# Second layer of a two-layer graph network: the edge projection is laid into the gather's ring slot, and an adding gather brings k and v

**Profiler page.** One profiled execution on the slowest core, in us unless ns is written; L12 is line 12 of the kernel. 1 busy time (PEld: TensorE's weight loads), 2 busy tenths in 40 slices (PEclk: granted clock), 3 DMA queues, 4 the chain that ended last, 5 costly groups with the idle time before them and its releaser, 6 DMA issues.

```text
span 2679.6 us, 42801 instructions
## 1 busy us (share of the span) xinstructions
PE 1791.4 (67%) x10667; PEld 1622.0 (61%) x10669; DVE 1181.6 (44%) x1642; ACT 894.9 (33%) x2327; POOL 1682.9 (63%) x1730
## 2 busy tenths in 40 slices
PE   0466666666666666658877777767777767407998
PEld 0466666666666566654766666666666666307996
DVE  6511111111111111114665565565565555598995
ACT  1444444444444444435111111110110111107885
POOL 3677777777777777752777777777777777301000
PEclk9666655555655655669655655565565666558999
DMA  3322222222222222212565665656656656417882
GB/s 78 94 72 74 73 74 73 72 75 78 72 74 73 73 72 76 74 44 83 167 170 165 174 172 163 172 165 170 172 167 171 171 162 172 133 36 244 256 258 96
DMA packets 310730, 332.39 MB, mean 124 GB/s; under 512 B 50899, under 2 KB 254972, under 8 KB 310714
## 3 DMA queue, kind: packets, MB, share of 16 engines
q0 software_dynamic: 67456, 165.54, 22.9%
q1 hardware_dynamic: 132682, 110.42, 14.0%
q10 hardware_dynamic: 110576, 56.24, 7.0%
HBM read 253.88 MB, written 79.36 MB: 124 GB/s over the span
## 4 chain that ended last, share of the span: by engine, by line
POOL 56%; issue 24%; PE 11%; DVE 5%; DMA 2%; ACT 2%; POOLq 0%; SPq 0%; DVEq 0%; ACTq 0%
POOL arena L599 28%; POOL arena L588 27%; PE acc L1362 7%; DVE arena L644 1%; DVE arena L918 1%; PE acc L1270 1%; DVE arena L877 1%; DMA arena<-h_d,arena 1%; PE acc L1389 0%; ACT arena L1013 0%; POOL arena L577 0%; POOL arena L613 0%; DVE arena L901 0%; DVE arena L910 0%; PE acc L1269 0%
## 5 line engine op out<-in xcount | busy, mean ns | idle before, releaser
L588 POOL DMA_INDIRECT arena<-h_d,arena x832 | 844.4, 1015 | 288.8 <-issue 264.8
L599 POOL DMA_INDIRECT arena<-kv_d,arena x832 | 800.8, 962 | 315.3 <-issue 253.0
L1228 PE MATMUL acc<-arena 128*128 128x128 f32 x1664 | 386.3, 426 | 230.8 <-ACT arena L1013 230.4
L1320 PE MATMUL acc<-we_s,arena 32*128 32x128 f32 x1664 | 377.8, 413 | 224.1 <-DVE arena L858 223.6
L1228 PEld LDWEIGHTS acc<-arena 128*128 128x128 f32 x1664 | 358.9, 327 | 237.4 <-issue 236.0
L1320 PEld LDWEIGHTS acc<-we_s,arena 32*128 32x128 f32 x1664 | 345.8, 311 | 249.0 <-DVE arena L858 247.1
L1013 ACT ACTIVATE arena<-arena 128x128 f32<-128x128 f32 x832 | 254.2, 387 | 591.9 <-DMA arena<-h_d,arena 591.6
L858 DVE TENSOR_TENSOR arena<-arena,acc 128x1024 f32<-128x1024 f32 x208 | 244.7, 1217 | 417.8 <-issue 315.9
L750 DVE COPY arena<-src_e 128x8 int32 (+1 forms) x104 | 18.3, 176 | 917.0 <-ACT arena L1013 917.0
L1108 ACT ACTIVATE arena<-acc 128x512 bf16<-128x512 bf16 x208 | 112.9, 594 | 917.5 <-issue 466.1
L1225 PEld LDWEIGHTS acc<-ones,arena 128*128 128x128 f32 x1664 | 307.3, 284 | 39.2 <-issue 39.2
(11 more groups left out here) (240 smaller groups left out, 1350.2 us busy)
## 6 DMA issues: line engine op xcount, KB each, us to landing
v_d<-arena ACTq DMA_DIRECT2D x104, 512.0 KB
arena<-v_d SPq DMA_DIRECT2D x104, 512.0 KB, 4.4
arena<-h_d,arena POOLq DMA_INDIRECT x832
arena<-kv_d,arena POOLq DMA_INDIRECT x832
arena<-attr_d SPq DMA_DIRECT2D x832, 16.0 KB
arena<-in_edge_attr SPq DMA_DIRECT2D x100, 128.0 KB, 2.5
attr_d<-arena SPq DMA_DIRECT2D x100, 128.0 KB
kv_d<-arena SPq DMA_DIRECT2D x6, 512.0 KB, 2.9
```

What stands on the lines that cost most here:

```text
L588: pool.indirect_dma_start(out=h_src[:, k, m, :], out_offset=None, in_=h_d, in_offset=bass.IndirectOffsetOnAxis(ap=src_ring[:, k, m:m + 1], ...
L599: pool.indirect_dma_start(out=kv_src[:, k, m, :, :].rearrange("p t f -> p (t f)"), out_offset=None, in_=kv_d, in_offset=bass.IndirectOffse ...
L1228: ins = T_.matmul(acc[:, bass.ds(b * P, P)], hot0[:, k, m, :], h_wgt[:, k, m, :], start=False, stop=True, skip_group_check=True)
L1320: ins = T_.matmul(bank(4 + j)[:, m * F:(m + 1) * F], attr_g[:, k, HALF * j + m, :], we_s[:, :], start=True, stop=True)
```

**Starting point.**

| what | before |
|---|---|
| median of 3 runs | 2689.09 us (2680.49 to 2698.2) |
| span of the profiled execution | 2679.6 us |
| busy over the span: GpSimd (POOL) | 1682.9 us, 63% |
| TensorE (PE) | 1791.4 us, 67% |
| VectorE (DVE) | 1181.6 us, 44% |
| ScalarE (ACT) | 894.9 us, 33% |
| second layer's gathers (L599), busy | 800.8 us in 832 |
| the chain that ended last, share of L599 | 28% |

**Computes.**

```
e  = edge_attr @ We                       # (edges, 32) @ (32, 128)
kj = k[src] + e ;  vj = v[src] + e
alpha = sum over a head of q[dst] * kj / sqrt(32)
alpha = segment softmax of alpha over dst
agg   = segment_sum(vj * alpha, dst)
out   = agg + x @ Wskip + bskip           # then two gelu layers, a residual
```

**Modification.** ScalarE now copies the edge projection of group g + 2 from PSUM into both halves (k and v) of its slot in `kv_src`, once the slot's former v rows have been sent out and its k rows multiplied. The gather then adds its rows to what lies in the slot (`compute_op=ALU.add`), and waits for that copy. VectorE no longer adds, and multiplies straight from `kv_src`; the v rows are sent from there too, after the gather has landed. TensorE projects the edges two groups ahead, and the attributes' loads wait for its projection in place of VectorE's add. The buffer `kv_edge` is unused; its room stays. What is left out below only renames semaphores and their start counts.

```diff
@@ -189,7 +189,7 @@
 
         src_ring1 = carve(4 * G, i32, fresh=True).rearrange("p (k s) -> p k s", k=4)
         kv_src = carve(4 * G * 2 * F).rearrange("p (k s t f) -> p k s t f", k=4, s=G, t=2)
-        kv_edge = carve(2 * G * 2 * F).rearrange("p (k s t f) -> p k s t f", k=2, s=G, t=2)
+        carve(2 * G * 2 * F)
         prod = carve(2 * HALF * F).rearrange("p (j n) -> p j n", j=2)
         hot_b = carve(2 * G * P // 2, bf16).rearrange("p (k s n) -> p k s n", k=2, s=G)
         hot_t = carve(2 * G * P // 2, bf16).rearrange("p (k s n) -> p k s n", k=2, s=G)
@@ -498,15 +498,20 @@
 
 
             attr_rows = attr_d.rearrange("(t c) e -> c t e", c=A)
-            with sp.Fori(0, NG // 2) as i:
+            def load_attr(first, k):
+                tiles = nc.values_load_multi_w_load_instructions(
+                    visit_row[0:1, 1, bass.ds(first, G)], engines=[mybir.EngineType.SP], min_val=0, max_val=T - 1,
+                    skip_runtime_bounds_check_because="the values are clamped on the chip")[1]
+                for m, t in enumerate(tiles):
+                    sp.dma_start(attr_g[:, k, m, :], attr_rows[:, bass.ds(t, 1), :].rearrange("c t e -> c (t e)")).then_inc(s_attr1[k], 16)
+
+            for k in range(2):
+                load_attr(G * k, k)
+            with sp.Fori(1, NG // 2) as i:
                 for k in range(2):
-                    sp.wait_ge(s_kve[1], 1 + 2 * i + k)
+                    sp.wait_ge(s_edge[1], 2 * i + k - 1)
                     sp.sem_inc(s_hop_sp, 1)
-                    tiles = nc.values_load_multi_w_load_instructions(
-                        visit_row[0:1, 1, bass.ds(16 * i + G * k, G)], engines=[mybir.EngineType.SP], min_val=0, max_val=T - 1,
-                        skip_runtime_bounds_check_because="the values are clamped on the chip")[1]
-                    for m, t in enumerate(tiles):
-                        sp.dma_start(attr_g[:, k, m, :], attr_rows[:, bass.ds(t, 1), :].rearrange("c t e -> c (t e)")).then_inc(s_attr1[k], 16)
+                    load_attr(16 * i + G * k, k)
 
 
             line_in(sp, 0)
@@ -594,12 +599,15 @@
             with pool.Fori(0, NG // 4) as i:
                 for k in range(4):
                     pool.wait_ge(s_src1[k], i + 1)
+                    for j in range(2):
+                        pool.wait_ge(s_laid[j], 4 * i + k + 1)
                     pool.sem_inc(s_hop_pool, 1)
                     for m in range(G):
                         pool.indirect_dma_start(out=kv_src[:, k, m, :, :].rearrange("p t f -> p (t f)"), out_offset=None, in_=kv_d,
-                                                in_offset=bass.IndirectOffsetOnAxis(ap=src_ring1[:, k, m:m + 1], axis=0)).then_inc(s_gath1[k], 16)
-
-            pool.wait_ge(s_score, NG)
+                                                in_offset=bass.IndirectOffsetOnAxis(ap=src_ring1[:, k, m:m + 1], axis=0),
+                                                compute_op=ALU.add).then_inc(s_gath1[k], 16)
+
+            pool.wait_ge(s_score, 1 + NG)
             for k in range(2):
                 pool.wait_ge(s_vout[k], 16 + 16 * (NG // 2))
             pool.memset(line_rows[:, NCH, :], 0.0).then_inc(s_pad, 1)
@@ -848,24 +855,19 @@
             hot_of(0, 0)
             with dve.Fori(0, NG // 4) as i:
                 for k in range(4):
-                    g_, p = 4 * i + k, k % 2
+                    g_ = 4 * i + k
                     hot_of(g_ + 1, k + 1)
-                    dve.wait_ge(s_vout[p], 16 + 16 * (2 * i + k // 2))
                     dve.wait_ge(s_gath1[k], 16 * G * i + 16 * G)
                     parts = [slice(HALF * j, HALF * (j + 1)) for j in range(2)]
                     for j in range(2):
-                        dve.wait_ge(s_edge[j], g_ + 1)
-                        V_.tensor_tensor(kv_edge[:, p, parts[j], :, :], kv_src[:, k, parts[j], :, :],
-                                         bank(4 + j).rearrange("p (s f) -> p s f", s=HALF).unsqueeze(2).to_broadcast([P, HALF, 2, F]),
-                                         ALU.add).then_inc(s_kve[j], 1)
-                    for j in range(2):
-                        dve.wait_ge(s_kve[j], 2 + g_ + 1)
                         dve.wait_ge(s_q[j], g_ + 1)
-                        V_.tensor_tensor(prod[:, j, :].rearrange("p (s f) -> p s f", s=HALF), kv_edge[:, p, parts[j], 0, :],
+                        if j == 0:
+                            dve.wait_ge(s_score, 1 + g_)
+                        V_.tensor_tensor(prod[:, j, :].rearrange("p (s f) -> p s f", s=HALF), kv_src[:, k, parts[j], 0, :],
                                          bank(2 + j).rearrange("p (s f) -> p s f", s=HALF), ALU.mult).then_inc(s_prod[j], 1)
                     src_of(g_ + 4, k)
                     for j in range(2):
-                        dve.wait_ge(s_prod[j], 1 + g_ + 1)
+                        dve.wait_ge(s_prod[j], 2 + g_ + 1)
                         red = V_.tensor_reduce(score[:, bass.ds(G * g_ + HALF * j, HALF), :],
                                                prod[:, j, :].rearrange("p (s h c) -> p s h c", s=HALF, h=H), AX.X, ALU.add)
                     red.then_inc(s_score, 1)
@@ -1100,19 +1102,40 @@
 
             act.wait_ge(s_n0act, LAST(act0))
             table_done(act)
-            with act.Fori(0, NG // 2) as i:
-                for k in range(2):
+            def lay_edge(g, k):
+                for j in range(2):
+                    act.wait_ge(s_edge[j], g + 1)
+                    act.sem_inc(s_hop_act, 1)
+                    e = bank(4 + j).rearrange("p (s f) -> p s f", s=HALF)
+                    for t in range(2):
+                        ins = S_.activation(kv_src[:, k, HALF * j:HALF * (j + 1), t, :], e, ACT.Copy)
+                    ins.then_inc(s_laid[j], 1)
+
+            def turn1(i, last=False):
+                for k in range(4):
+                    g_ = 4 * i + k
+                    if not (last and k >= 2):
+                        act.wait_ge(s_vout[k % 2], 16 + 16 * (2 * i + k // 2))
+                        for j in range(2):
+                            act.wait_ge(s_prod[j], 1 + g_)
+                        lay_edge(g_ + 2, (k + 2) % 4)
                     for j in range(2):
-                        act.wait_ge(s_hott[j], 2 * i + k + 1)
+                        act.wait_ge(s_hott[j], g_ + 1)
                         act.sem_inc(s_hop_act, 1)
-                        S_.activation(hot_t[:, k, HALF * j:HALF * (j + 1), :],
+                        S_.activation(hot_t[:, k % 2, HALF * j:HALF * (j + 1), :],
                                       bank(j).bitcast(bf16)[:, 0:HALF * P].rearrange("p (s e) -> p s e", s=HALF), ACT.Copy).then_inc(s_hotc[j], 1)
-                    act.wait_ge(s_kve[1], 2 + 2 * i + k + 1)
+                    act.wait_ge(s_gath1[k], 16 * G * i + 16 * G)
                     act.sem_inc(s_hop_act, 1)
-                    act.dma_start(v_d[bass.ds(2 * i + k, 1)].rearrange("g p s f -> p (g s) f"), kv_edge[:, k, :, 1, :]).then_inc(s_vout[k], 16)
-
-
-            act.wait_ge(s_score, NG)
+                    act.dma_start(v_d[bass.ds(g_, 1)].rearrange("g p s f -> p (g s) f"), kv_src[:, k, :, 1, :]).then_inc(s_vout[k % 2], 16)
+
+            for k in range(2):
+                lay_edge(k, k)
+            with act.Fori(0, NG // 4 - 1) as i:
+                turn1(i)
+            turn1(NG // 4 - 1, last=True)
+
+
+            act.wait_ge(s_score, 1 + NG)
             for k in range(2):
                 act.wait_ge(s_vout[k], 16 + 16 * (NG // 2))
             for n in range(0, NCH, U):
@@ -1304,7 +1327,16 @@
 
             pe.wait_ge(s_n0act, LAST(act0))
             pe.wait_ge(s_n0dve, LAST(dve0))
-            with pe.Fori(0, NG // 2) as i:
+            def edge_rows_of(g, i, k, first=False):
+                pe.wait_ge(s_attr1[k], 16 * G * i + 16 * G)
+                for j in range(2):
+                    if not first:
+                        pe.wait_ge(s_laid[j], g)
+                    for m in range(HALF):
+                        ins = T_.matmul(bank(4 + j)[:, m * F:(m + 1) * F], attr_g[:, k, HALF * j + m, :], we_s[:, :], start=True, stop=True)
+                    ins.then_inc(s_edge[j], 1)
+
+            def turn1(i, last=False):
                 for k in range(2):
                     g_ = 2 * i + k
                     blocks = load_blocks(pe, 16 * i + G * k)
@@ -1313,15 +1345,11 @@
                         for m in range(HALF):
                             ins = T_.transpose(bank(j).bitcast(bf16)[:, m * P:(m + 1) * P], hot_b[:, k, HALF * j + m, :], identb[:, :])
                         ins.then_inc(s_hott[j], 1)
-                    pe.wait_ge(s_attr1[k], 16 * G * i + 16 * G)
-                    for j in range(2):
-                        pe.wait_ge(s_kve[j], 2 + g_)
-                        for m in range(HALF):
-                            ins = T_.matmul(bank(4 + j)[:, m * F:(m + 1) * F], attr_g[:, k, HALF * j + m, :], we_s[:, :], start=True, stop=True)
```

(21 more changed lines are left out.)

**Forecast.** GpSimd's gather issue, about 10.1 us a group of eight, was taken to bound the edge stage. 2689 + 25.5 (late start) - 2.4 (end) = 2712; with a toll of some 8 us, 2720 us, range 2698 to 2980.

**After the run.** New time over old: 1.194, so slower.

The changed kernel took 3217.45 us against 2691.3 us, medians of four runs each: the ratio is 1.194, with a 95% interval of 1.190 to 1.199. That is 526 us slower, far above the forecast range.

What follows compares the result with a forecast made beforehand.

Steps and rivals of the forecast that it cites:

- the toll of an adding gather: Second layer's edge stage: the extra cost of gathers that add, likeliest some 8 us in all, range left open upwards.
- The sentence before it: If GpSimd needs even 0.1 us more a gather, 832 gathers add 83 us.
- The mechanism feared: Adding, which reads the slot too, might double the gathers' 37.3% of DMA engine time, bringing the engines to 97%.
- The start: Edge stage's start: the first gather must wait for the first edge projection and copies, leaving near 1277, 25.5 us later.
- The small saving forecast at the end: Between last gather and scores, one VectorE step of 2.35 us falls away, counted as 2.4 us saved.
- Freed time on VectorE: Edge stage: taking two adds of 1217 ns a group from VectorE frees time off the path, since GpSimd sets the pace.
- the faster case: VectorE's adds had disturbed GpSimd's issue or transfers; without them 0.05 us less a gather, 42 us, near 2670; over 1% faster 0.06.

**Why the prediction was wrong.**

The forecast was 2720 us, within 2698 to 2980; the kernel took 3217.45.

**The main cause.** In this stage GpSimd issues 832 gathers one behind the other and waits for nothing, before and after. A gather that adds takes 1544 ns to issue where a plain one took 962: 582 ns x 832 = 484 us, and the stage grew by 483.8 us. Undoing the addition alone brought the kernel from 3217 to 2775 us. Adding in the otherwise untouched old kernel gave 3223 us. That this lies so near 3217 is chance: in that kernel the first gather left 46 us earlier, but VectorE's one-hot comparison held an issue in nearly every group, which brought the mean to 1599 ns and cost about as much. With the comparison cut to an eighth the mean was 1541 ns and the time 3173 us, 476 us above the kernel before for the addition by itself.

**The step that failed** is the toll of an adding gather, taken as "some 8 us as the likeliest". It measured 476 us between kernels (3173 against 2697 us) and 484 by the issue's own time. The sentence before it had the right lever, 83 us for each 0.1 us of issue, but for the toll itself no row of the kernel before bore a number, since it has no adding gather. The profile priced the start and the end of the stage and left open the part that is multiplied by 832 on the limiting engine; the range should have been wide by that factor.

**The mechanism feared was not the one that acted.** The forecast looked at the DMA engines: their share for gathers would double and bring them to 97%. Engine time per adding gather did double, from 7.5 to 15.0 us, but all queues reached only 68%, because GpSimd issued less often. Halving the bytes cut the gathers' share from 50.8% to 29.7% and left issue at 1542 ns. GpSimd pays by itself: with adding and plain gathers in turn, adding issues took 1.55, 1.42 and 1.35 us for 128, 64 and 32 rows, plain ones beside them, where nothing held them, 0.99, 0.93 and 0.89. The DMA queue shows about 144 packets for an adding gather against 48 for a plain one (46685 / 326 and 11368 / 238); whether the additional packets and the dearer issue have one root in GpSimd's program, no run here separates. The Trainium skill, "DMA: Bandwidth & Descriptors", section "SWDGE vs HWDGE vs iDMA", says that accumulating DMAs go by GpSimd's software descriptor generation alone, so there is no other queue to move such a gather to; no run here tries one. The same page's section "Anatomy of one DMA" calls descriptor generation "small, variable". Here the measurement decides otherwise, as far as the issue stands for it: its 0.95 or 1.54 us set the stage's pace.

**The start was right in kind and too small.** The first gather moved not by the forecast 25.5 us but by 47.4. 20.1 us of it is the wait for the query projection as the old profile had it (1251.76 to about 1271.9), and 5.8 us the first edge projection and its copies. The other 21.5 us are the projection itself: its last piece was stored at 1293.4. Between 1240 and 1290 us TensorE's granted clock was 0.83 of 2.4 GHz in the old profile and 0.55, nearly all at 1.2 GHz, in the new one. In the 50 us before that the two were alike, TensorE 37.9 and 37.4 us busy at a granted clock of 0.80 and 0.79; why the clock then fell in one and rose in the other stays open. A profile of the old order with an adding gather also had 0.52 there, and its first gather still left at 1252.9, because it did not wait for TensorE. Two kernels in the new order with 0.81 and 0.83 sent theirs at 1278.2 and 1277.7, where the forecast had put it (1277). So the new wait costs 25 us, and up to 22 more when the clock is low. The small saving forecast at the end, 2.4 us for VectorE's missing step, was there: the last scores stood 4.7 us behind the last issue in place of 6.9. What follows took 7 us longer, for a reason that no run here shows.

**Freed time on VectorE was worth nothing, as forecast.** With the plain gather in the new order, VectorE's two adds gone, the kernel was still 3% slower than before: in its profile the first gather left 44.7 us later, and the stage took 49.4 us more. That was no pause of GpSimd, whose gaps stayed at 0.3 us, but a longer mean issue, 1022 ns in place of 962: once in nearly every group an issue began while VectorE compared for the one-hots, and took 1.58 us on average in place of 0.95. In the kernel before, the two mostly missed each other: only 16 of its 832 issues took over 1.2 us. Nor were the adds in GpSimd's way, as the faster case would have had it: in the kernel before, the 220 issues that began inside an add took 0.95 us like the rest, and in the old kernel with adding gathers 113 such issues kept their 1.54 us.

**What the forecast missed though it was small here.** The new order chains TensorE and ScalarE: edge projection, its copies, the one-hots' copies, the picking of q, the transposes, and again the edge projection. With the plain gather and the comparison cut short, this loop ran at 1087.6 / 104 = 10.46 us a group, above the old stage's 1054.1 / 104 = 10.1, and GpSimd waited 45 us in all for its copies. TensorE's granted clock was 0.51 in that stage, nearly all at 1.2 GHz, so at a higher clock this limit could lie elsewhere; no run here shows it. Even an adding gather as cheap as a plain one would have left the change slower.

**What to carry to other kernels.**

Price a new form of an instruction on the limiting engine before anything else: a fraction of a microsecond times its count is the whole outcome, and the profile of a kernel that has no such instruction can't give it, so measure one such instruction alone or keep the range open by the count. Before work is moved away from an engine, look at which wait ends last in that stage; if that engine idles there, its relief buys nothing, and every new hand-over puts a wait at the start of the stage or a link in a loop. A load that waits only for its data is also shielded from TensorE's clock, and loses the shield when its buffer has to be filled first.

**What the runs showed of the hardware.**

- An adding gather of 128 rows takes GpSimd 1.54 us to issue, a plain one 0.95, whether a row has 512 bytes or 1 KB. Only 2.1 ns a row of the adding one grow with the rows (64 to 128 rows); at 32 rows it still takes 1.35 us.
- A gather's issue that starts while VectorE compares two SBUF inputs is held: 1.88 us in place of 0.95, and 2.10 in place of 1.54. With the comparison cut to an eighth, mean issue fell from 1022 to 948 ns and from 1599 to 1541. An elementwise add with one input in PSUM does not do this: 220 plain and 113 adding issues that began inside one kept their 0.95 and 1.54 us. The Trainium skill, "SBUF — State Buffer", section "Who interferes with whom", has the rule: a VectorE instruction with two SBUF inputs contends with a GpSimd instruction that reads SBUF, and the second to start blocks. The traces agree, if the issue's reading of its indices from SBUF is what is held; that part is inferred. The same section infers that such an instruction leaves descriptor generation alone; for the issue of a gather as a whole the measured 1.88 in place of 0.95 us decides otherwise. The kernel before escaped mostly by phase: its comparison began 0.05 us behind the start of an issue (1604.82 after 1604.77) and ended just as the next began, and the mean from 1500 to 1800 us stayed at 959 ns.
- The DMA engines needed twice the time for an adding gather of 128 rows of 1 KB, 15.0 against 7.5 us summed over the sixteen, in about 144 packets rather than 48.
